# Decay matrix of a state-space layer: from segment sums by matmul to spread cumulated sums and bounded differences on ScalarE

### Which function is being tuned?

```python
# L = 1024 tokens, DIM 512, H = 128 heads of 64, G = 8 groups, state N = 128, chunks of CS = 128
proj = layernorm(x) @ in_proj_w.T                       # gate 8192, conv 10240, dt 128
hBC  = silu(causal_conv4(proj_conv) + conv_b)           # x, B, C
dt   = softplus(proj_dt + dt_bias);  A_dt = -exp(A_log) * dt
A_cumsum = cumsum(A_dt within a chunk)
Lmat = exp(segment_sum(A_dt))                           # [s, l]: exp(cum[l] - cum[s]) for l >= s, else 0
Gm   = einsum('clhn,cshn->clsh', C, B)
Y_diag = einsum('clsh,cshp->clhp', Gm * Lmat, x * dt)
states = B * exp(cum_last - cum) summed over the chunk with x * dt, carried from chunk to chunk
y    = Y_diag + (C @ states) * exp(cum) + D * x
out  = x + (rmsnorm(y) * norm_w * silu(gate)) @ out_proj_w.T * silu(ffn_with_lora(xn))
```

### What does the change do?

The cumulated sums go to DRAM once in float32. For each unit a DMA spreads the 8 heads' 128 sums over all partitions (512 KB in SBUF), and ScalarE computes relu(cum[s] - cum[l]) per head, 8 activations of 128 x 128 with cum[s] as the bias from `tm`, which has a fourth plane for it. `seg_exp` reads that from SBUF and writes exp(-...) to `p_seg`. The matmuls, their operands, the preparation of these on GpSimd, and the clamp go; the upper bound of 1 in `masked` goes too. In the start-up a fourth quantity is transposed into `tm`.

```diff
             def load_seg(g, u):   ->   load_cum(g, u), after load_gate in the unit
-                ge(sp, s_seg, (unit(g, u) - 1).times(2))
-                src = seg_d[bass.ds(g * 2 * HH + (u // C) * HH, HH), :, (u % C) * P:(u % C + 1) * P]
-                sp.dma_start(seg_r[0:3, u % 2], src.rearrange("h k l -> k h l")).then_inc(s_segr[u % 2], 16)
-                sp.dma_start(seg_l[3:SEGK, u % 2], src.rearrange("h k l -> (h k) l")).then_inc(s_segr[u % 2], 16)
+                ge(sp, s_exp, (unit(g, u) - 1).times(2))
+                n = fixed((g * 2 + u // C) * HH)
+                src = cum_d[u % C:u % C + 1, bass.ds(n, HH)].rearrange("a h l -> a (h l)")
+                sp.dma_start(cum[:, u % 2].rearrange("p h l -> p (h l)"), src.to_broadcast([P, HH * P])
+                             ).then_inc(s_cumld[u % 2], 16)
...
+            def fall(g, u):
+                g, u = (g + 1, 0) if u == UNITS else (g, u)
+                c, hb = u % C, u // C
+                ge(act, s_cumld[u % 2], At(g, 128, 16 * (u // 2 + 1)))
+                if c == 0:
+                    ge(act, s_hg[hb], At(g, 16, 16))
+                for h in range(HH):
+                    ins = act.activation(cum[:, u % 2, h], cum[:, u % 2, h], ACT.Relu,
+                                         bias=tm[:, hb, 3, c, h:h + 1], scale=-1.0)
+                    if h % 4 == 3:
+                        ins.then_inc(s_fall, 1)
...
             def seg_exp(g, u):
                 for b in range(2):
-                    ge(act, s_clamp, U + 1)
-                    act.activation(p_seg[:, b], p_seg[:, b], ACT.Exp).then_inc(s_exp, 1)
+                    ge(act, s_fall, U.times(2) + b + 1)
+                    ge(act, s_m, U.times(2) + b - 1)
+                    act.activation(p_seg[:, b], cum[:, u % 2, 4 * b:4 * b + 4].rearrange("p h l -> p (h l)"), ACT.Exp,
+                                   scale=-1.0).then_inc(s_exp, 1)
...
             def body(g):          # ScalarE
                     for t in early_split(g, u):
                         split_hi(t)
+                    if more:
+                        fall(g, u + 1)
                     if now:
                         from_psum(now[0], 0)
...
             def masked(g, u):     # VectorE
-                    dve.scalar_tensor_tensor(out=m_t[:, b * 4:b * 4 + 4],
-                                             in0=p_seg[:, b].rearrange("p (h l) -> p h l", h=4), scalar=1.0,
-                                             in1=g_cur[:, u % C][:, None, :].to_broadcast([P, 4, P]),
-                                             op0=ALU.min, op1=ALU.mult).then_inc(s_m, 1)
+                    dve.tensor_tensor(m_t[:, b * 4:b * 4 + 4], p_seg[:, b].rearrange("p (h l) -> p h l", h=4),
+                                      g_cur[:, u % C][:, None, :].to_broadcast([P, 4, P]), ALU.mult).then_inc(s_m, 1)
...
-            def clamp(g, u):
-                ge(dve, s_seg, unit(g, u).times(2) + 2)
-                v = p_seg[:].rearrange("p b (h l t) -> p (b h) l t", h=4, t=2)[:, :, :, 0]
-                dve.tensor_scalar(v, v, 0.0, None, ALU.min).then_inc(s_clamp, 1)
...
                     if not (is_last(g) and u == UNITS - 1):
                         decayed_c(g, u + 1)
-                        clamp(g, u + 1)
...
-            def segment(g, u, b):
-                if b == 0:
-                    ge(pe, s_segr[u % 2], At(g, 256, 32 * (u // 2 + 1)))
-                ge(pe, s_m, U.times(2) + b - 1)
-                pe.matmul(p_seg[:, b], seg_l[:, u % 2],
-                          seg_r[:, u % 2, 4 * b:4 * b + 4].rearrange("p h l -> p (h l)"),
-                          start=True, stop=True).then_inc(s_seg, 1)
...
             def body(g):          # TensorE
                     if now:
                         project(now[0], 0)
-                    if more:
-                        segment(g, u + 1, 0)
-                    if now:
                         project(now[0], 1)
-                    if more:
-                        segment(g, u + 1, 1)
                     chunk(g, u)
```

More of the change, by code:

```diff
@@ L41 @@
 UNITS = 2 * C
-SEGK = 3 + 3 * HH
-BIG = 30000.0
-TMW = 3 * C * HH
+TMW = 4 * C * HH
 PLAN = [[("x", 0)], [("g", 0)], [("x", 1)], [("g", 1)], [("x", 2)], [("g", 2)], [("x", 3)], [("g", 3)],
@@ L123, in sem @@
             return ctx.enter_context(nc.semaphore(name))
-        seg_d = nc.dram_tensor("seg_d", [H, 3, L], BF16).ap()
+        cum_d = nc.dram_tensor("cum_d", [C, H, P], F32).ap()
         tm_d = nc.dram_tensor("tm_d", [NHG, P, TMW], F32).ap()
@@ L143, in build @@
         acc = sb("acc", [P, C, DIM])
-        tm = sb("tm", [P, 2, 3, C, HH])
+        tm = sb("tm", [P, 2, 4, C, HH])
         d_par = sb("d_par", [P, 2, TH])
@@ L157, in build @@
         eb = sb("eb", [P, 2, HH, P])
-        seg_r = sb("seg_r", [P, 2, HH, P], BF16)
-        seg_l = sb("seg_l", [P, 2, P], BF16)
+        cum = sb("cum", [P, 2, HH, P])
         m_t = sb("m_t", [P, HH, P])
@@ L202, in build @@
         s_sgld = [sem("s_sgld0"), sem("s_sgld1")]
-        s_segr = [sem("s_segr0"), sem("s_segr1")]
+        s_cumld = [sem("s_cumld0"), sem("s_cumld1")]
         s_hg = [sem("s_hg0"), sem("s_hg1")]
@@ L207, in build @@
         s_wolo = sem("s_wolo")
-        s_seg = sem("s_seg")
         s_exp = sem("s_exp")
+        s_fall = sem("s_fall")
         s_m = sem("s_m")
@@ L218, in build @@
         s_cd = sem("s_cd")
-        s_clamp = sem("s_clamp")
         s_sdec = sem("s_sdec")
@@ L255, in build @@
         s_mv0 = sem("s_mv0")
-        s_part = sem("s_part")
         s_diag = sem("s_diag")
@@ L269, in build @@
         s_lgst = sem("s_lgst")
-        s_segst = sem("s_segst")
+        s_cumst = sem("s_cumst")
         s_tmst = sem("s_tmst")
         s_dve = sem("s_dve")
-        s_pool = sem("s_pool")
         s_fwld = sem("s_fwld")
@@ L361, in build @@
         tmp = x_tm[:, 0].rearrange("p c n -> p (c n)").rearrange("p (a b) -> p a b", a=4)
-        staging = x_tm[:, 1].rearrange("p c n -> p (c n)")[:, 0:NHG * TMW].rearrange("p (g q c h) -> p g q c h", g=NHG, q=3, c=C)
+        staging = x_tm[:, 1].rearrange("p c n -> p (c n)")[:, 0:NHG * TMW].rearrange("p (g q c h) -> p g q c h", g=NHG, q=4, c=C)
         mf = eb[:].rearrange("p b h l -> p b (h l)")
-        parts = eb[:].rearrange("p b h l -> p (b h l)").bitcast(BF16)[:, 0:3 * L].rearrange("p (k l) -> p k l", k=3)
-        rest_of = c_nx[:].rearrange("p c l -> p (c l)")
         w_hi1 = w_hi[:, 1].rearrange("p k n -> p (k n)")[:, 0:KD * NLR]
@@ L424, in load_tile, with load_cum @@
                              ).then_inc(s_raw[t.slot], 16)
-            def load_seg(g, u):
-                ge(sp, s_seg, (unit(g, u) - 1).times(2))
-                src = seg_d[bass.ds(g * 2 * HH + (u // C) * HH, HH), :, (u % C) * P:(u % C + 1) * P]
-                sp.dma_start(seg_r[0:3, u % 2], src.rearrange("h k l -> k h l")).then_inc(s_segr[u % 2], 16)
-                sp.dma_start(seg_l[3:SEGK, u % 2], src.rearrange("h k l -> (h k) l")).then_inc(s_segr[u % 2], 16)
+            def load_cum(g, u):
+                ge(sp, s_exp, (unit(g, u) - 1).times(2))
[3 more added lines that the diff above has]
+                             ).then_inc(s_cumld[u % 2], 16)
             def load_half_group(g, hg):
@@ L436, in load_half_group @@
                 U = unit(g, (hg - 1) * C)
-                all_ge((s_xdt, U))
+                all_ge((s_xdt, U), (s_exp, U.times(2)))
                 sp.dma_start(tm[:, hg].rearrange("p q c h -> p (q c h)"),
@@ L522, in _ @@
             sp.dma_start(lg_d, lgT).then_inc(s_lgst, 16)
-            sp.wait_ge(s_part, 3)
-            sp.dma_start(seg_d.rearrange("h k l -> h k l"), parts).then_inc(s_segst, 16)
+            sp.wait_ge(s_cum, 1)
+            sp.dma_start(cum_d.rearrange("c h l -> h c l"), tmp[:, 1].rearrange("p (c l) -> p c l", c=C)
+                         ).then_inc(s_cumst, 16)
             sp.wait_ge(s_e, 1)
@@ L527, in _ @@
                          ).then_inc(s_est, 16)
-            sp.wait_ge(s_tmv, 6)
+            sp.wait_ge(s_tmv, 8)
             sp.dma_start(tm_d.rearrange("g p n -> p g n"), staging.rearrange("p g q c h -> p g (q c h)")
                          ).then_inc(s_tmst, 16)
[L531 to L534, removed]
+            sp.wait_ge(s_cumst, 16)
+            load_cum(0, 0)
+            load_cum(0, 1)
             sp.wait_ge(s_tmst, 16)
@@ L560, in body @@
                         store_gate(t)
+                    load_gate(g, u)
                     if not (is_last(g) and u + 2 >= UNITS):
-                        load_seg(g, u + 2) if u + 2 < UNITS else load_seg(g + 1, u + 2 - UNITS)
-                    load_gate(g, u)
+                        load_cum(g, u + 2) if u + 2 < UNITS else load_cum(g + 1, u + 2 - UNITS)
                     for t in (x_before(g, u - 1) if u else [] if is_first(g) else x_before(g - 1, UNITS - 1)):
@@ L651, in _ @@
             pool.memset(mask[:], 1.0).then_inc(s_set, 1)
-            pool.memset(seg_r[:], -1.0).then_inc(s_set, 1)
```

(60 more changed lines are left out.)

### What does the profiler show before the change?

One profiled execution on the slowest core, in us unless ns is written; L12 is line 12 of the kernel. 1 busy time (PEld: TensorE's weight loads), 2 busy tenths in 40 slices (PEclk: granted clock), 3 DMA queues, 4 the chain that ended last, 5 costly groups with the idle time before them and its releaser, 6 DMA issues. The chain is left out here.

```text
span 1856.9 us, 29042 instructions
## 1 busy us (share of the span) xinstructions
PE 1740.6 (94%) x10246; PEld 1317.2 (71%) x10372; DVE 1419.7 (76%) x1590; ACT 1168.6 (63%) x1528; POOL 1244.1 (67%) x1238
## 2 busy tenths in 40 slices
PE   6789999999999999999999998999999999999895
PEld 4567767777677777777677776777677776777674
DVE  7769786887769887787859878697877878697654
ACT  4357666667557666666657666676666676676542
POOL 5327666687658766586666876587756877588563
PEclk9899999999999999999999999999999999999898
DMA  3335434554446444454444544454444543455331
GB/s 116 108 109 179 134 133 134 145 174 149 138 121 185 141 149 145 130 174 147 131 143 142 177 130 131 139 175 142 156 139 132 179 144 129 137 184 171 116 115 68
DMA packets 214867, 264.14 MB, mean 142 GB/s; under 512 B 17377, under 2 KB 153697, under 8 KB 214724
## 3 DMA queue, kind: packets, MB, share of 16 engines
q1 hardware_dynamic: 214724, 262.28, 45.6%
HBM read 190.01 MB, written 72.22 MB: 141 GB/s over the span
## 5 line engine op out<-in xcount | busy, mean ns | idle before, releaser
L1222 PE MATMUL pa<-xn_hi,w_hi 128*128 128x512 f32 x1160 | 491.1, 423 | 29.2 <-DVE m_t L987 16.8
L1222 PE MATMUL pa<-xn_hi,w_lo 128*128 128x512 f32 x1160 | 460.0, 397 | 0.0
L1222 PE MATMUL pa<-xn_lo,w_hi 128*128 128x512 f32 x1160 | 459.9, 396 | 0.0
L958 DVE SCALAR_TENSOR_TENSOR cv<-raw,w_par,cv 128x1023 f32<-128x1023 f32 (+2 forms) x240 | 380.3, 1585 | 67.0 <-ACT cv L767 58.3
L600 POOL TENSOR_TENSOR w_lo<-w_raw,w_hi 128x512 fp32r<-128x512 f32 x144 | 201.3, 1398 | 229.7 <-issue 117.3
L647 POOL TENSOR_TENSOR yg_lo<-yg,yg_hi 128x512 fp32r<-128x512 f32 x128 | 192.3, 1502 | 206.2 <-ACT yg_hi L798 206.2
L1222 PEld LDWEIGHTS pa<-xn_hi,w_hi 128*128 128x128 f32 x1160 | 220.7, 190 | 61.6 <-issue 15.8
L1222 PEld LDWEIGHTS pa<-xn_hi,w_lo 128*128 128x128 f32 x1160 | 218.9, 189 | 52.6
L1222 PEld LDWEIGHTS pa<-xn_lo,w_hi 128*128 128x128 f32 x1160 | 219.8, 189 | 46.6 <-issue 0.2
L752 ACT ACTIVATE raw<-pa 128x512 f32<-128x512 f32 x160 | 92.8, 592 | 213.7 <-PE pa L1222 213.7
L777 ACT ACTIVATE xT<-cv 128x1024 f32<-128x1024 f32 x72 | 76.3, 1059 | 224.1 <-DVE cv L958 220.6
(11 more groups left out here) (201 smaller groups left out, 3277.7 us busy)
## 6 DMA issues: line engine op xcount, KB each, us to landing
sgx_in<-sgx_d SPq DMA_DIRECT2D x128, 512.0 KB, 3.7
eb<-e_d SPq DMA_DIRECT2D x112, 512.0 KB, 4.3
w_raw<-w_in SPq DMA_DIRECT2D x145, 260.0 KB, 4.0
sgx_d<-sg_out SPq DMA_DIRECT2D x68, 512.0 KB, 5.6
sgx_d<-cv SPq DMA_DIRECT2D x60, 512.0 KB, 3.5
wo_raw<-w_out SPq DMA_DIRECT2D x16, 1032.0 KB, 6.2
acc<-hidden SPq DMA_DIRECT2D x4, 512.0 KB, 5.0
seg_r<-seg_d SPq DMA_DIRECT2D x128, 6.0 KB
```

The source lines that it names most:

```text
L958: dve.scalar_tensor_tensor(out=cv[:, j:L], in0=raw[:, 0:L - j], scalar=w_par[:, t.slot, 3 - j:4 - j], in1=cv[:, j:L], op0=ALU.mult, op1=AL ...
L1222: ins = pe.matmul(out, a, b, start=first and i == 0, stop=last and i == n - 1)
```

### How long did it take before?

| | |
|---|---|
| measured | 1858.0 us (1855.14 to 1858.49) |
| profiled execution | 1858.68 us, span 1856.9 us, mean granted TensorE clock 0.986 |
| busy: TensorE matmul / weight load | 1740.6 us (94%) / 1317.2 us (71%) |
| busy: VectorE | 1419.7 us (76%) |
| busy: ScalarE | 1168.6 us (63%) |
| busy: GpSimd | 1244.1 us (67%) |
| DMA | 264.14 MB, 45.6% of 16 engines' span |
| clamp, L997 on VectorE | 128 of 693 ns, 88.7 us |
| exponential, L793 on ScalarE | 256 of 580 ns, 137.1 us |
| mask, L987 on VectorE | 256 of 679 ns, 163.6 us |

### What was predicted before the run?

The prediction took TensorE, busy for 94% of the span, to bound the kernel. It summed 1858 - 70 (segment matmuls) - 15 (old-bank wait) + 17 (TensorE waiting for ScalarE) to about 1790 us, range 1760 to 1845.

### Faster or slower?

Slower: a run takes 2.3% more time than it did.

The changed kernel took 1898.34 us (median of 4, 1895.57 to 1906.42) beside 1858.1 us: a ratio of 1.0233, 95% interval 1.0205 to 1.0261. By the medians it is slower by 40 us, by the ratio by 43 us; the forecast was 1790 us.

A forecast was written before the change was run, and what follows sets the result against it.

The forecast's parts named there:

- the new block would fall where ScalarE waits for the projection: On ScalarE: most of the Relu block falls into its projection waits, 213.7 us in 105 waits.
- 17 us: At TensorE's wait for ScalarE's C tile activation: some 2 us more in each of 8 groups, entered as +17.
- the slower outcome would be this loop: Consecutive convolved tiles' loop grows 2.3 us: 1980 us if all 128 units pay, 1875 if half; slower given 0.10.
- the gain set against it: In the slower case, 85 us gained was set against a loss of 206 us if all 128 units pay.
- the passes would take 293 us of ScalarE: On ScalarE: 1,024 Relu passes of about 286 ns, 293 us in all, 2.3 us in each of 128 units.
- 256 segment matmuls were worth 61 to 82 us: On TensorE: removing 256 slots of 0.24 to 0.32 us gives 61 to 82 us, all on the path.
- their wait for the old bank 15 more: On TensorE: bank 0's segment matmul waited for VectorE's read, holding the projection 16.8 us; 15 counted as gain.
- The upper 0.32: On TensorE: a segment matmul's slot, up to 0.32 us with the turn to the next kind of work.
- 64 MB of transfers would fit into engines under half busy: On the DMA engines: the 64 MB of spread sums fit, as the engines are under half busy.
- the clamp's 88.7 us on VectorE might help: On VectorE: removing the clamp, 88.7 us, helps most where VectorE is nearly full; nothing was counted for it.

### Why was the prediction wrong?

The kernel was forecast at 1790 us and took 1898. The main cause: the eight Relu passes, a block of 2.44 us on ScalarE in each of 128 units, were put at the head of ScalarE's unit, and there they stand in a closed loop with VectorE. The kernel without these passes, all else as changed, took 1816.8 us, a ratio to the kernel before of 0.9776 instead of 1.0233: the passes cost 4.6%, some 85 us. In the groups before the last it is the place that costs, not the amount: with all eight passes run a unit earlier, in ScalarE's wait for the taps, a mean head group (groups 2 to 7) took 210.6 us, beside 211.6 us with no passes at all and 221.6 us in the changed kernel. The whole kernel with the passes moved took 1848.6 us, so 50 us came back. In its profiled execution nearly all of the rest stood in the last group (208.7 us, beside 167.3 us without passes), where the clock was lower; the cause of that part stays open. That ScalarE was simply too full there is not excluded: in the unit ahead of the last half group it was busy for 10.78 of 11.15 us, beside 8.43 of 11.16 without the passes.

Point by point:

- *That the new block would fall where ScalarE waits for the projection, but for 17 us.* This is the step that failed. That wait was 213.7 us over the whole span and fell to 58.1 us, so it took in at most about half of the 312 us. The rest met units where that wait was short or absent. Where a B, C and x tile are convolved one after another, ScalarE arrives late and did not wait for the projection before the change either: there the passes are followed by the PSUM reads, the first tap, the exponential, VectorE's mask and taps, and the next silu, each waiting for the one before. From the silu of the C tile to that of the x tile it was 11.63 us before the change, 13.97 after it, 11.64 without the passes and 11.64 with the passes moved. At the end of a group two blocks of passes met one wait of 1.57 us for the projection between the silus of two x tiles, 23.51 us apart before the change, 25.75 after it and 23.44 without the passes. So the loss lies in the last unit of a group, the first, and the three around the B, C and x tiles, 1.3 to 2.4 us in each. Not every unit that grew did so by the passes: unit 11 of 16, with two tiles, took 19.5 us before the change, 21.2 without the passes and 20.8 with them. The 17 us had been put at TensorE's wait for the silu of the C tile, which went only from 14.2 to 18.3 us; its waits for the silu of the x tile went from 7.7 to 29.1 us (18.4 without the passes) and for ScalarE's read of the gate tile from 9.6 to 31.0 us (21.4 without them). Total slack was spent as if every unit had the same share of it.
- *That the slower outcome would be this loop, 1875 us if half the units paid.* The mechanism was the right one; the chance of a slower kernel was put at 0.10. With 85 us lost to the passes, about 35 units' worth of 2.44 us came through, about a quarter of the 128. It still came out above 1875 us, since the gain set against it was not 85 us but 54, less 12 for the transfers.
- *That the passes would take 293 us of ScalarE.* They took 311.8 us, 388 ns each where 286 was worked out, and 2.44 us for eight back to back where 2.3 was said. The Trainium skill, "ScalarE: Activation LUTs", section "What ACT_TABLE_LOAD costs", has for an activation with a pointer bias 280 ns and 0.833 ns a column, which makes 387 ns for 128 columns; the trace agrees with 388. The size of this term was not the fault.
- *That 256 segment matmuls were worth 61 to 82 us, and their wait for the old bank 15 more.* With passes and big transfers both taken away, only the removal was left: 1801.5 us, a ratio of 0.9709, so 54 us for all of it. A slot was 0.23 us (an undisturbed unit went from 12.68 to 12.23 us for two of them), which makes 59 us. The upper 0.32 was a misreading: the turn to the p_y matmuls takes 0.32 us with no segment matmul in front too. Some of the gain went to the clock: in unit 11 of the third group it was 0.92 instead of 1.00, with 21.29 us instead of 19.63. The 15 us for the old bank were not measured by themselves.
- *That 64 MB of transfers would fit into engines under half busy.* They cost 12 us without the passes and, in a single execution, 24 us with them, though the DMA share of the span only rose from 45.6% to 52.9%. The spread transfer is issued ahead of the store of the skip term, for which the next first tap waits; that wait grew from 10.5 to 28.6 us, and to 11.0 us again with 4 KB transfers. With the transfer issued behind the store the kernel took 1884.6 us, which gives back about half of the 24 us; then VectorE waited longer for the gate transfer, 69.3 us instead of 54.7.
- *That the clamp's 88.7 us on VectorE might help.* VectorE's load fell by 102 us, and its mask then waited 205.2 us for the exponential, where it had waited 14.0. No run took the clamp away by itself; what it was worth lies within the 54 us.

Together, on the scale of 1855 us: 54 us gained by the removal, 12 lost by the transfers, 85 by the passes, so 43 lost. Each is the step from one kernel to the next, so the sum closes by itself.

That Relu might need a table of its own was no part of it: the loads of tables stand at 127 and 120 times 1283 ns before and after. The Trainium skill, "ScalarE: Activation LUTs", section "Table sets: the hidden batching unit", says that cheap functions such as relu are in every set, and the trace agrees.

What stays open is why each variant, the removal alone too, has stretches at the lower of the two clock levels (1.2 of 2.4 GHz) in the middle of the span. Between 165 and 1735 us the clock records of the traces hold 51 us at the lower level in the changed kernel, 31 us without the passes and 31 us with the removal alone, and none in the kernel before. So little of the passes' 85 us can be the clock there: they add some 20 us at half the rate, about 10 us of TensorE time as an estimate. Over the whole span it is 99 us with the passes and 54 without, about 22 us by the same estimate.

### What carries over to other kernels?

Sum up slack by unit and by place in the list, not over the span: an engine that is idle a third of the time can have none where the new work stands. Before work is added to an in-order engine, follow the loop through that place from an event to the same event one step later; if no wait for something outside the loop lies in it, the whole length of the addition goes into the period, and the cure is to run it a step earlier, inside a wait that the trace shows. What a small instruction costs on a full engine is the change in the distance of starts when it is gone, not the distance to the next kind of work.

### What did the runs show of the hardware?

- The last half group has two speeds with the same 75 matmuls a unit: 10.28 us at a granted TensorE clock of 1.00, and 17.16 us at a mean of 0.70. With the passes moved, it stayed at the slower one for the rest of the span, after a unit at 0.77 and a unit at 0.92 in which TensorE was busy for 8.43 of 11.15 and 6.29 of 10.77 us; the kernel without the passes had 8.42 of 11.16 and 5.87 of 9.94 us there, at 0.85 and 0.95, and came back to 1.00. Ten executions of the kernel with the passes moved took from 1838 to 1868 us.
- The 126 spread transfers of 512 KB, for which ScalarE shows no wait in the traces, still moved the time by 0.7% and, in a single execution, by 1.3%. With 4 KB in their place the first tap's wait for a store fell from 28.6 to 11.0 us and VectorE's wait for the gate transfer from 54.7 to 39.9 us.
